# A graph network's last stage: three of 25 node tiles summed by dense counts between the gathered chunks of the others

## What was changed

The last stage gathers 22 tiles only, all with 34 chunks (748 in all). The other three tiles (320 node places, nodes 2816 on) are done 16 nodes at a time, one group in each of the blocks 1 to 20. For a group, eight windows of 128 edges are taken after one another: VectorE builds one-hots of the edge's place in its source tile (128), of its source tile, node and relation (800 columns), and of the time weights; TensorE multiplies them into dense counts per source tile, node and relation in PSUM (`dense_build`, one after each of the chunks 14 to 21); ScalarE copies those into S in SBUF; VectorE splits the time weights in three bf16 parts (`dense_times`). From chunk 24 on TensorE multiplies all 25 tiles of H3 (three parts, resident in SBUF) by S, 304 columns each (`dense_apply`). The products of the three tiles lie in the last block, after its chunks 14, 20 and 26. Also, the one-hots of relations and time weights become one matrix of 19 x 16 columns, so that a chunk has one matmul per part where there were two, and the block's windows are five of 26 nodes where there were four of 32. Columns of the three tiles (keys and weights) are prepared in earlier stages by a few small operations.

```diff
     assert len(BUF) == -(-BLC // RJ) and LASTC % RJ == 0 and R == 16
-    QD = P // 4
-    QLAST = [max(n for n in range(BLC) if RANGE[n] // QD <= q) for q in range(4)]
-    QFIRST = [min(n for n in range(BLC) if (RANGE[n] + RD - 1) // QD >= q) for q in range(4)]
-    assert all(QFIRST[q] > QLAST[q - 2] for q in (2, 3)) and QLAST[3] == BLC - 1
-    IXEND = [QLAST[0] + 1, QLAST[1] + 1, QLAST[2] + 1, BLC]
+    RK3 = R + 3
...
+    QD = 26
+    QN = -(-P // QD)
+    QLAST = [max(n for n in range(BLC) if RANGE[n] // QD <= q) for q in range(QN)]
+    QFIRST = [min(n for n in range(BLC) if (RANGE[n] + RD - 1) // QD >= q) for q in range(QN)]
+    assert all(QFIRST[q] > QLAST[q - 2] for q in range(2, QN)) and QLAST[QN - 1] == BLC - 1
+    assert RK3 * QD <= 512 and QN % 2 == 1
+    IXEND = [n + 1 for n in QLAST]
     RING = BLC
+    DT = 3
+    GT = NT - DT
+    DN = 16
+    DW = DN // WD
+    DG = GT - 2
+    DALL = DG * DN
+    DWIN = DG * DW
+    D0 = GT * P // WD
+    DX = 2
+    DK = RK3 * DN
+    KD = NT * WD * R
+    KA = 13 * WD * R
+    BUILD, APPLY = 14, 24
+    assert GT * P + DALL >= N and D0 % P == 0 and D0 // P + DX == WT and DWIN <= DX * P and D0 + DWIN <= NW
...
@@ -571,15 +619,14 @@
                                              bass.IndirectOffsetOnAxis(ap=idxs[:, n:n + 1], axis=0)
                                              ).then_inc(landed[n // RJ], 16)
-                with pool.Fori(0, NT - 1) as b:
-                    gather_block(b, BLC)
-                gather_block(NT - 1, LASTC)
+                with pool.Fori(0, GT) as b:
+                    gather_block(b)
             with pool.Else():
                 y_rows = y_dram.rearrange("n (r f) -> (n r) f", f=F)
                 relation_weights(Chain(pool, g_poolch))
                 pool.sem_inc(g_wr, 1)
                 pool.wait_ge(s_cols, 1)
-                pool.wait_ge(s_cols16, 1)
+                pool.wait_ge(s_cols16, 2)
...
@@ -1003,6 +1061,50 @@
                               iota_f[:, 0:RD].unsqueeze(2).to_broadcast([P, RD, RJ])).then_inc(s_wparts, 1)
                 dve.wait_ge(s_wparts, 2)
+                dense = Chain(dve, s_dco)
+                v.tensor_copy(dcols[:, 0, :], loB[:, D0:D0 + DWIN])
+                v.tensor_copy(dcols[:, 1, :], keyD)
+                v.tensor_scalar(d_ints[:, 0, :], keyD, 4, None, ALU.logical_shift_right)
+                v.tensor_scalar(d_ints[:, 1, :], keyD, R - 1, None, ALU.bitwise_and)
+                dense.step(v.tensor_scalar(d_ints[:, 2, :], keyD, 4, 65, ALU.logical_shift_right, ALU.bitwise_and))
+                dense.here()
+                v.tensor_copy(dcols[:, 2:5, :], d_ints[:, 0:3, :])
+                for k in range(3):
+                    dense.step(v.tensor_copy(d_part[:, k, :], wD))
+                    dense.here()
+                    dense.step(v.tensor_copy(dcols[:, 5 + k, :], d_part[:, k, :]))
+                    dense.here()
+                    if k < 2:
+                        dense.step(v.tensor_tensor(wD, wD, dcols[:, 5 + k, :], ALU.subtract))
+                        dense.here()
+                def dense_onehots(b, w):
+                    def field(f):
+                        return dcols[:, f, ds(b * DW + (w - DW), 1)]
+                    dve.wait_ge(s_dbu, b * DW + (w + 1))
+                    h = w % 2
+                    v.tensor_scalar(d_lo[:, h, :], iota_h[:, 0:P], field(0), None, ALU.is_equal)
+                    v.tensor_scalar(d_key[:, h, :], iota_h[:, 0:KD], field(1), None, ALU.is_equal)
+                    for k in range(3):
+                        v.tensor_scalar(d_tim[:, h, k, :], iota_h[:, 0:WC], field(2), field(5 + k), ALU.is_equal,
+                                        ALU.mult)
+                    v.tensor_scalar(d_typ[:, h, :], iota_h[:, 0:R], field(3), None, ALU.is_equal)
+                    v.tensor_scalar(d_rel[:, h, :], iota_h[:, 0:WD], field(4), None, ALU.is_equal).then_inc(s_doh, 1)
+                def dense_times(b):
+                    dve.wait_ge(s_dev, b * DW + (DW + 2))
+                    for k in range(3):
+                        to = S[:, :, (R + k) * DN:(R + k + 1) * DN]
+                        if k < 2:
+                            v.tensor_copy(to, St).then_inc(s_dsp, 1)
+                            dve.wait_ge(s_dsp, b * 4 + (2 * k + 1))
+                            v.tensor_tensor(St, St, to, ALU.subtract).then_inc(s_dsp, 1)
+                            dve.wait_ge(s_dsp, b * 4 + (2 * k + 2))
+                        else:
+                            v.tensor_copy(to, St).then_inc(s_dtm, 1)
                 def block_columns(b):
...
                     last.then_inc(s_rel, 1)
                     for j in range(cn):
-                        v.tensor_scalar(oh_seg[:, to, j, :], iota_h, now[:, n + j, 0:1], None, ALU.is_equal)
+                        v.tensor_scalar(oh_all[:, to, j, 0:RC], iota_h[:, 0:RC], now[:, n + j, 0:1], None,
+                                        ALU.is_equal)
                     dve.wait_ge(s_rel, b * len(BUF) + (u + 1))
-                    for k in range(3):
-                        last = v.tensor_tensor(view(oh_tim[:, to, k * RD * RJ:(k + 1) * RD * RJ]), view(oh_rel[:, to, :]),
-                                               wpart[:, k, n:n + cn].unsqueeze(1).to_broadcast([P, RD, cn]), ALU.mult)
-                    last.then_inc(s_ohr, 1)
...
                 dve.sem_inc(s_fin, FS)
+                dve.sem_inc(s_doh, DW)
+                dve.sem_inc(s_dsp, 4)
                 block_columns(0)
                 for u in range(len(BUF)):
                     onehots(0, u)
-                def onehots_block(b, chunks):
+                with dve.Fori(1, DG + 1) as b:
                     block_columns(b)
-                    for u in range(-(-chunks // RJ)):
+                    for u in range(3):
                         onehots(b, u)
-                        if u == 2:
-                            result(b - 1)
-                            store(b - 1)
-
-                with dve.Fori(1, NT - 1) as b:
-                    onehots_block(b, BLC)
-                onehots_block(NT - 1, LASTC)
-                result(NT - 1)
-                store(NT - 1)
+                    result(b - 1, b - 1)
+                    store(b - 1, b - 1)
+                    for u, windows in ((3, (0, 1)), (4, (2, 3, 4, 5, 6)), (5, (7,))):
+                        onehots(b, u)
+                        for w in windows:
+                            dense_onehots(b, w)
+                    dense_times(b)
+                    onehots(b, 6)
+                block_columns(GT - 1)
+                for u in range(len(BUF)):
+                    onehots(GT - 1, u)
+                    if u > 1 and u - 2 <= DT:
+                        tile = GT - 2 if u == 2 else GT + u - 3
+                        result(GT - 4 + u, tile)
+                        store(GT - 4 + u, tile)
+                result(NT - 1, GT - 1)
+                store(NT - 1, GT - 1)
             with dve.Else():
...
                 a.copy(h2T[:, t * P:(t + 1) * P], bank[4 + t % 2][:, 0:P]).then_inc(s_htd, 1)
             with act.If(fast == 1):
-                a.copy(idxs, srcC[:, 0:BLC]).then_inc(s_idx, 4)
+                a.copy(idxs, srcC[:, 0:BLC]).then_inc(s_idx, QN)
+                act.sem_inc(s_dev, DW + 2)
...
+                def window(b, q, more):
+                    act.wait_ge(s_used, b * BLC + (RING + QLAST[q] + 1))
+                    d0, d1 = q * QD, min(P, (q + 1) * QD)
+                    a.copy(aggn[:, :, d0:d1], bank[q % 2][:, 0:RK3 * QD].rearrange("p (k d) -> p k d", d=QD)[
+                        :, :, 0:d1 - d0]).then_inc(s_wind, 1)
+                    if more:
+                        i0 = IXEND[q - 1] if q else 0
+                        a.copy(idxs[:, i0:IXEND[q]],
+                               srcC[:, ds(b * BLC + (BLC + i0), IXEND[q] - i0)]).then_inc(s_idx, 1)
+                def ends(b):
+                    a.copy(cntT, bank[2][0:R, DK:DK + P]).then_inc(s_timd, 1)
+                    a.copy(h2Tt, h2T[:, ds(b * P, P)]).then_inc(s_timd, 1)
+                def dense_window(b, w):
+                    act.wait_ge(s_dbu, b * DW + (w + 3))
+                    if w == 0:
+                        act.wait_ge(s_dap, b)
+                    low, high = bank[4 + 2 * (w % 2)], bank[5 + 2 * (w % 2)]
+                    seg = S[:, :, 0:R * DN].rearrange("p s (r d) -> p s d r", d=DN)[:, :, w * WD:(w + 1) * WD, :]
+                    sn = KA // (WD * R)
+                    for s0, s1, of, cols in ((0, sn, low, KA), (sn, NT, high, KD - KA)):
+                        a.copy(seg[:, s0:s1], of[:, 0:cols].rearrange("p (s d r) -> p s d r", d=WD, r=R))
+                    a.copy(St[:, :, w * WD:(w + 1) * WD],
+                           low[:, KA:KA + WC].rearrange("p (s d) -> p s d", d=WD)).then_inc(s_dev, 1)
+                def dense_sums(b):
+                    act.wait_ge(s_dap, b + 1)
```

(179 more changed lines are left out.)

94 lines of the change are left out of this document (67 added, 27 removed).

## What the kernel has to compute

```python
h = relu(layernorm(x))
msg = h[src]
seg = dst * R + edge_type
agg = segment_sum(msg, seg, n * R)                    # per node and relation
cnt = segment_sum(ones, seg, n * R)
agg = (agg / max(cnt, 1)).reshape(n, R, F)
x_rgcn = einsum('nrd,rdo->no', agg, W) + h @ root + bias
w = exp(-0.1 * td); w = w / (w.sum() + 1e-8)          # td from edge_weight
agg_t = segment_sum(msg * w[:, None], dst, n)
x_time = agg_t / clip(deg, 1)[:, None]
hh = relu(x_rgcn + x_time @ tp_w + tp_b)
x = x + layernorm(hh) * gamma + beta
```

## Where the time went without the edit

| | |
|---|---|
| median of 3 runs | 1900.3 us |
| the profiled execution's own time | 1905.75 us |
| its span | 1903.7 us |
| TensorE matmul busy | 1502.9 us (79%) |
| VectorE busy | 1170.6 us (61%) |
| GpSimd busy | 1123.2 us (59%) |
| ScalarE busy | 360.7 us (19%) |
| TensorE's mean granted clock | 0.843 of full speed |
| stretch 1100 to 1300 us: TensorE, VectorE, ScalarE, GpSimd busy | 160.22, 108.88, 17.78, 151.85 us |

### Profiler output for the unedited kernel

How to read it: one execution, slowest core, us unless ns; L and a number is a source line. 1 busy time by engine, 2 the same in 40 slices (tenths; PEclk the granted TensorE clock), 3 DMA queues, 4 the chain that set the end, 5 groups by cost and what they waited for, 6 DMA issues and landing times.

```text
span 1903.7 us, 42935 instructions
## 1 busy us (share of the span) xinstructions
PE 1502.9 (79%) x16187; PEld 1113.9 (59%) x16187; DVE 1170.6 (61%) x3773; ACT 360.7 (19%) x830; POOL 1123.2 (59%) x1087
## 2 busy tenths in 40 slices
PE   3746998995888899668777888778887888878886
PEld 3633665554866677436555666556665666656654
DVE  7989995205898888534554555555555455554554
ACT  7164555000222222310010000000001000000000
POOL 1500000782777774057777777777777777777772
PEclk9977999997599999767888888887788788887887
DMA  4302200311111111023222222332222222222221
GB/s 118 99 1 95 123 2 15 152 65 50 48 47 48 47 49 28 27 82 81 79 78 79 80 78 80 80 80 80 79 79 78 80 78 80 80 79 80 80 78 35
DMA packets 65418, 133.03 MB, mean 70 GB/s; under 512 B 19891, under 2 KB 45478, under 8 KB 64055
## 3 DMA queue, kind: packets, MB, share of 16 engines
q0 software_dynamic: 47280, 99.19, 19.4%
q1 hardware_dynamic: 18052, 32.56, 4.9%
HBM read 114.44 MB, written 17.24 MB: 69 GB/s over the span
## 4 chain that ended last, share of the span: by engine, by line
PE 32%; POOL 24%; DVE 17%; issue 15%; DMA 8%; ACT 2%; DVEq 1%; POOLq 0%; SPq 0%; ACTq 0%
POOL arena L570 17%; PE bank L1640 9%; POOL H L549 7%; PE bank L1472 6%; DMA arena<-table_scratch,arena 6%; DVE oh_words L846 4%; DVE arena L1055 3%; PE bank L1660 3%; PE bank L1643 2%; PE bank L1645 2%; PE bank L1449 2%; PE bank L1476 2%; DMA H<-table_scratch,H 1%; DVE arena L698 1%; PE bank L1489 1%
## 5 line engine op out<-in xcount | busy, mean ns | idle before, releaser
L570 POOL DMA_INDIRECT arena<-table_scratch,arena x831 | 798.6, 961 | 335.0 <-issue 232.0
L1640 PE MATMUL bank<-arena 128*128 128x256 bf16 (+15 forms) x3369 | 589.7, 282 | 58.7 <-DMA arena<-table_scratch,arena 58.4
L1643 PE MATMUL bank<-arena 128*128 128x48 bf16 x2493 | 506.5, 225 | 0.0
L1640 PEld LDWEIGHTS bank<-arena 128*128 128x128 bf16 x3369 | 313.3, 110 | 141.0 <-DMA arena<-table_scratch,arena 68.2
L1030 DVE TENSOR_TENSOR arena<-arena 128x80 bf16<-128x80 bf16 (+1 forms) x342 | 86.6, 294 | 385.2 <-PE bank L1645 381.9
L1643 PEld LDWEIGHTS bank<-arena 128*128 128x128 bf16 x2493 | 278.2, 112 | 1.3
L549 POOL DMA_INDIRECT H<-table_scratch,H x196 | 211.8, 1081 | 64.9 <-issue 54.0
L1472 PE MATMUL bank<-arena,H 128*128 128x400 bf16 x1200 | 229.4, 337 | 3.0 <-DVE H L383 3.0
L1330 ACT COPY arena<-bank 128x512 f32<-128x512 f32 x98 | 59.0, 602 | 879.3 <-PE bank L1645 879.3
L1034 DVE TENSOR_SCALAR arena<-iota_h,arena 128x256 bf16<-128x256 int16 x831 | 181.5, 295 | 0.0
L1645 PE MATMUL bank<-arena 128*16 128x16 bf16 x831 | 157.1, 189 | 0.0
(11 more groups left out here) (248 smaller groups left out, 1877.1 us busy)
## 6 DMA issues: line engine op xcount, KB each, us to landing
arena<-table_scratch,arena POOLq DMA_INDIRECT x831
spill_scratch<-arena SPq DMA_DIRECT2D x4, 2500.0 KB, 7.8
arena<-spill_scratch SPq DMA_DIRECT2D x4, 2500.0 KB, 9.6
H<-table_scratch,H POOLq DMA_INDIRECT x196
table_scratch<-H SPq DMA_DIRECT2D x5, 480.0 KB, 2.9
table_scratch<-H SPq DMA_DIRECT2D x1, 1600.0 KB, 7.1
out_dram<-arena SPq DMA_DIRECT2D x24, 64.0 KB
edge_scratch<-arena SPq DMA_DIRECT2D x1, 1160.2 KB
```

Of the source, the lines that this page charges most:

```text
L570: g.indirect_dma_start(ring[:, n, :], None, table3, bass.IndirectOffsetOnAxis(ap=idxs[:, n:n + 1], axis=0)).then_inc(landed[n // RJ], 16)
L1640: t_.matmul(bank[q % 2][:, (a0 - q * QD) * R:(a1 - q * QD) * R], row, seg[:, (a0 - d0) * R:(a1 - d0) * R], start=False, stop=False, skip_g ...
L1643: t_.matmul(bank[2][:, 0:3 * P].rearrange("p (k d) -> p k d", d=P)[:, :, d0:d0 + RD], row, tim, start=False, stop=False, skip_group_check= ...
```

## A guess before measuring

Gathers bound the kernel before; afterwards a chain in each block would: 60 us against 43 in 20 blocks, +340, less 105, plus about 15, +250; with overlap +220, so 2120 us, range 2020 to 2215.

## On the chip

Run time went up by 28.6%.

The kernel after takes 2444.1 us (median of 4 runs, 2442.2 to 2448.1) against 1901.3 before (4 runs): 1.286 times as long, 95% interval 1.284 to 1.288. The direction was as forecast; the loss of 543 us is more than twice the 220 us of the prediction, and the time lies above its range.

What follows compares the result with a forecast made beforehand.

Steps and rivals of the forecast that it cites:

- The gathers no longer set the pace: Last stage: GpSimd's gathers, 1.26 us a chunk, bound the kernel before the change but would not after it.
- The dense work is a chain behind the result: Blocks with dense work: it follows VectorE's result of the block before, step by step, 60 us a block against 43.
- the prediction's sum: One block: 12.5 to products' end, 12.4 result and one-hots, 13.5 windows, 4.5 copy and split, 17 chunks and products: 60 us.
- stands until 1628.1: Block before the change: TensorE ends the products at 1615.7 and waits until 1628.1 for VectorE to finish the result.
- the last window's copy (two of about 400 columns, at 0.6 per 512): End of a block's dense windows: this copy, with the split of the time weights, takes 4.5 us.
- Some overlap: In the chain of a block: overlap lowers 60 us to 58.5, and the total from +250 to +220 us.
- The 105 us of saved gathers: Last stage: 83 chunks fewer at 1.26 us each save 105 us if the gathers still set the pace.
- the 15 for the results at the end: End of the kernel: the three tiles' results add about 15 us.
- The strongest way to the other side: Dense windows run in TensorE's and VectorE's gaps, blocks stay at 43 to 45 us, about 1830 us; faster had chance 0.1.

## Looking back

### Why the prediction was right in direction and too low

The main cause of the measured loss: the dense work of three tiles does not run in the gaps of the other 22, but stretches each of 20 blocks from 43.1 to 73.3 us. 12.1 us a block come from a ScalarE copy that writes single bf16 values 32 bytes apart (73.3 against 61.1 us, the copies falling from 2.10 to 0.50 us each), and 16.7 from the rest of the dense work (61.1 against 44.4), of which 9.4 went when only its order was changed (51.7). The 1.3 us that are left (44.4 against 43.1) came without any dense work, with gathers that the merged one-hots held up. The measured parts, by medians:

| part | us | from |
|---|---|---|
| fewer gathers, without any dense work | -37 | 1861.3 against 1898.5 before |
| dense work, with copies that write 64 bytes on end | +344 | 2205.6 against 1861.3 |
| the copies as the change has them | +239 | 2444.1 against 2205.6 |

They add to 546 us and not 543, as the kernel before was measured anew (1898.5 us) for the first row.

- **"The gathers no longer set the pace": right.** GpSimd stood 403 of 1000 us for ScalarE's indices and for TensorE, where before it had stood 12 of 600 us for others.
- **"The dense work is a chain behind the result": right in mechanism; that the size fits is in part luck.** With only the layout of the copy's target changed, a block took 61.1 us where the prediction's sum said 60. One such block, predicted and measured: start to products' end 12.5 and 9.9 (from the last product with S at about 1302.8, by the clear at 1303.95 and its wait of 1.1, to 1312.7); result and next one-hots 12.4 and 12.5; VectorE's eight windows 13.5 and 17; last copy and split 4.5 and 5; ten chunks with 75 products 17 and 17. A start 2.6 us too long and windows 3.5 us too short nearly cancel. (That TensorE "stands until 1628.1" in the block before the change was a misreading: its chunks ran on to 1623.2 and it stood 4.9 us; the sum, which counts VectorE's 12.4 us, does not hang on it.) Moving the products into the next block, where TensorE stands while VectorE forms the result, and ScalarE's square root ahead of a copy that had come to wait for them, took the kernel from 2205.6 to 2004.4 us without less work in a block (there the sums land one group late and the last group's are left out); so 201 of the 344 us come from the order and its waits and not from the amount of work; TensorE's granted clock rose with it, from 0.84 to 0.93, and its share was not separated. The other 143 us were not taken apart.
- **The step that failed: "the last window's copy (two of about 400 columns, at 0.6 per 512)".** It took the price of a copy that writes 32 values on end (0.6 us for 512), and so counted the copies as hidden but for the last. That term is mis-sized fourfold, and the overlap built on it failed. This one writes bf16 values one by one, 32 bytes apart: 2.1 us each, 3.45 us a window with the small copy, 27.7 us for the eight, longer than the 13.5 of VectorE's windows that were to set the pace. Changing only the order in which the copy runs, so that two neighbours are written in turn, took it to 0.53 us and the kernel to 2198.8 us (one run). Of the 324 us by which the prediction was too low, this is about 240.
- **"Some overlap": failed.** 58.5 us a block, where the sum gave 60, had no ground in any measured row: with fast copies 61.1 were measured, 2.6 x 20 = 52 us more.
- **The last block.** It took 51 us before, with 15 chunks; 19 more at 1.26 us and the "about 15" for the three tiles' results make 90. It took 117 us (2323.4 to 2440.3), 27 more: its four products and four results follow one another, with TensorE standing 8.8, 10.4 and 10.3 us for VectorE's one-hots behind them.
- **The 105 us of saved gathers, and the 15 for the results at the end: the saving mis-sized.** Without dense work the time from the first gather's start to the last's was 972.0 us against 1050.6 before, so 79 us were saved and not 105, as the merged one-hots hold gathers up; and from the last gather's start to the end of the span it was 66.2 us against 31.6, so the end cost 35 and not 15. Some 40 us were there to win (37 by medians), before any price of the dense work, where the prediction had 90.

The strongest way to the other side, that the dense windows run in the gaps, would have needed blocks of 43 to 45 us; the shortest measured with all of a block's dense work was 51.7.

### What to carry to other kernels

A gap in an engine's timeline is only free for work that is ready then: before work is put into gaps, follow one block round its waits and ask what each new step waits for and who waits for it. Price a copy by a row with the same pattern of writes, not by its column count: the copy here was 4 times as long as one of the same size. When one step is moved, look for what waits behind it in an in-order queue: here a square root behind a window copy held back most of the gain, and the move alone gave 46 of 201 us. A cheap instruction in a gap can still slow another engine: the longer one-hots, on an engine with time to spare, held up one gather in nine.

### What the runs showed of the hardware

- ScalarE, 384 or 416 values per partition from PSUM, cast to bf16: 2098 ns where each value lies 32 bytes from the one before, 528 ns for pairs side by side with the same jumps between them, 500 ns for 64 bytes on end. The small copy of 50 values behind it, itself unchanged, was recorded with 523 ns behind the slow casts and 219 behind the fast ones. So the length of a record can depend on the instruction ahead; why, no run shows.
- VectorE's merged one-hot of 240 values, written value by value into rows of 304, took 1.2 us, where three operations of 80 took 0.44 together. Whether that is the same effect was not tried.
- GpSimd's gathers went from a mean of 963 to 1000 ns without any dense work. The trace shows which: 53 of 461, those that start within 0.25 us after the start of a merged one-hot of 1.0 to 1.2 us (or 0.02 us before it), last until 0.3 us after its end, 1.06 to 1.54 us; the others have a mean of 956 ns. By the Trainium skill ("SBUF — State Buffer", section Who interferes with whom) a VectorE instruction with two SBUF inputs contends with GpSimd's reads. The merged one-hot has two inputs in SBUF, and these 53 gathers agree with the rule; no run here tells it from an effect of the instruction's length alone.
